# Gate/up by Strassen products: P4 - P5 seeded into a PSUM bank, P1 and P7 accumulated on it, neighbouring tiles interleaved

**Trace summary.** How to read it: one execution, slowest core, us unless ns; L and a number is a source line. 1 busy time by engine, 2 the same in 40 slices (tenths; PEclk the granted TensorE clock), 3 DMA queues, 4 the chain that set the end, 5 groups by cost and what they waited for, 6 DMA issues and landing times.

```text
span 4718.4 us, 69162 instructions; the slowest of 8 cores (4668.8 to 4718.4 us)
## 1 busy us (share of the span) xinstructions
PE 4636.3 (98%) x22224; PEld 2127.9 (45%) x22224; DVE 3168.4 (67%) x5223; ACT 977.7 (21%) x1639; POOL 68.7 (1%) x109
## 2 busy tenths in 40 slices
PE   7998999999999999999999999999999999999999
PEld 3443444444444444444444444544444444444444
DVE  3545657767677775776767775677676776567755
ACT  2111133111111104311111111421111111231111
POOL 1000000000000000000000000000000000000000
PEclk9998999999999999999999999999999999999999
DMA  9686454455553431545454343244545443334433
GB/s 145 150 188 196 113 152 151 153 170 164 173 164 132 163 104 59 175 159 179 156 183 155 131 160 92 75 166 157 174 157 174 156 147 134 108 97 143 160 140 131
DMA packets 245901, 693.98 MB, mean 147 GB/s; under 512 B 19504, under 2 KB 113712, under 8 KB 245296
## 3 DMA queue, kind: packets, MB, share of 16 engines
q10 hardware_dynamic: 82944, 469.27, 28.8%
q0 software_dynamic: 30864, 87.04, 9.6%
q1 hardware_dynamic: 131744, 133.25, 9.3%
HBM read 624.47 MB, written 118.49 MB: 157 GB/s over the span
## 4 chain that ended last, share of the span: by engine, by line
PE 93%; DMA 5%; DVE 1%; issue 1%; ACTq 0%; SPq 0%; ACT 0%; POOL 0%; DVEq 0%; POOLq 0%
PE BANK L741 42%; PE BANK L749 28%; PE BANK L702 14%; PE BANK L838 5%; PE BANK L715 4%; DMA RNG<-wgu_b 2%; DMA RNG<-wgu 1%; PE BANK L693 1%; PE BANK L680 1%; DMA xb<-XS 0%; DMA XS<-xb 0%; DMA wgu_b<-RNG 0%; DVE X L1218 0%; DMA X<-x 0%; SPq L561 0%
## 5 line engine op out<-in xcount | busy, mean ns | idle before, releaser
L741 PE MATMUL BANK<-U,RNG 128*128 128x512 bf16 x6960 | 1620.3, 380 | 3.0 <-ACT SG L924 2.2
L749 PE MATMUL BANK<-HW 128*128 128x512 bf16 x5952 | 1289.7, 379 | 0.0
L741 PEld LDWEIGHTS BANK<-U,RNG 128*128 128x128 bf16 x6960 | 680.3, 98 | 829.8 <-issue 21.2
L749 PEld LDWEIGHTS BANK<-HW 128*128 128x128 bf16 x5952 | 582.3, 98 | 702.3
L741 PE MATMUL BANK<-XN,RNG 128*128 128x512 bf16 x2784 | 716.1, 380 | 34.7 <-DVE U L1159 22.6
L702 PE MATMUL BANK<-XN,RNG 128*128 128x512 bf16 x3072 | 674.1, 379 | 0.0
L1218 DVE SCALAR_TENSOR_TENSOR X<-BANK,X 128x512 bf16<-128x512 f32 x512 | 342.0, 682 | 427.5 <-PE BANK L749 426.4
L917 ACT ACTIVATE U<-BANK 128x512 f32<-128x512 f32 x348 | 207.7, 597 | 1233.8 <-PE BANK L741 1232.8
L702 PEld LDWEIGHTS BANK<-XN,RNG 128*128 128x128 bf16 x3072 | 297.9, 98 | 347.4
L741 PEld LDWEIGHTS BANK<-XN,RNG 128*128 128x128 bf16 x2784 | 271.0, 98 | 368.6 <-issue 49.7
L1166 DVE TENSOR_TENSOR U<-U,BANK 128x512 f32<-128x512 f32 x348 | 239.4, 688 | 289.0 <-PE BANK L741 289.0
(11 more groups left out here) (76 smaller groups left out, 1905.1 us busy)
## 6 DMA issues: line engine op xcount, KB each, us to landing
RNG<-wgu_b ACTq DMA_DIRECT2D x348, 896.0 KB, 4.8
HW<-wd_b ACTq DMA_DIRECT2D x116, 768.0 KB, 11.0
xb<-XS SPq DMA_DIRECT2D x92, 512.0 KB, 3.7
XS<-xb SPq DMA_DIRECT2D x368, 128.0 KB, 4.1
o<-X POOLq DMA_DIRECT2D x15, 2048.0 KB, 10.9
RNG<-wvq_b ACTq DMA_DIRECT2D x56, 512.0 KB, 3.5
wgu_b<-RNG SPq DMA_DIRECT2D x24, 896.0 KB, 7.0
RNG<-wgu POOLq DMA_DIRECT2D x36, 512.0 KB, 10.7
```

The costliest lines, as they stand in the source:

```text
L741: mm = t.matmul(out, w[:, 128 * k:128 * (k + 1)], x, start=(k == 0 and CHAIN[j] == j), stop=(k == 3), skip_group_check=(CHAIN[j] != j))
L749: mm = t.matmul(bank(*group), H[:, T * i + 128 * c:T * i + 128 * (c + 1)], down_weights(f, hs)[:, D * i + 512 * n:D * i + 512 * (n + 1)], ...
```

**Starting point.**

| | kernel before |
|---|---|
| time, median of 3 runs | 4730.69 us (4723.16 to 4808.6) |
| time of the profiled execution: its span, slowest core (core 3) | 4718.4 us (cores 4668.8 to 4718.4) |
| granted TensorE clock, mean of each core | 0.996 to 0.999 |
| TensorE matmuls busy | 4636.3 us, 98% |
| VectorE busy | 3168.4 us, 67% |
| ScalarE busy | 977.7 us, 21% |
| DMA queue of weights: moved, share of 16 engines | 469.27 MB, 28.8% |
| chain that ended last | PE 93%, DMA 5%, DVE 1%, issue 1% |

**Task.**

```python
def ffn(x, w_gate, w_up, w_down):          # hidden 3072, int weights / 127
    h = silu(x @ wg.T) * (x @ wu.T)
    return h @ wd.T

x = x + 0.5 * ffn(layernorm(x))
q, v = x_n @ Wq.T, x_n @ Wv.T              # x_n = layernorm(x), 16 heads of 64
state = ema_scan(sigmoid(beta), v)
y = layernorm_affine(q * state) * silu(x_n @ Wg.T)
x = x + y @ Wo.T
x = x + 0.5 * ffn(layernorm(x))
```

**Patch.** P1 no longer has a bank of its own that starts from zero. VectorE writes P4 - P5 into that bank, and P1 is accumulated on it (C = P1 + P4 - P5), then P7 on that, which gives C11 in PSUM. ScalarE copies C to SBUF before P7 overwrites it, VectorE makes Z = C - P2 of the copy and C22 = P6 + Z; so three sums a tile on VectorE for five, four activations on ScalarE for three. The silu of C11 reads the PSUM bank. TensorE takes the products of neighbouring tiles interleaved: 5, 4 of tile m, then 7, 6 of tile m - 1, then 3, 1, 2 of tile m. The matmuls are the same in number and shape. ScalarE now issues a tile's refill after silu of C12, behind the down weights in the first tile.

```diff
@@ -54,11 +54,27 @@
 
-PRODUCTS = (5, 4, 1, 3, 2, 7, 6)
+FIRST = (5, 4)
+MIDDLE = (3, 1, 2)
+ENDING = (7, 6)
 CHAIN = {5: 5, 3: 5, 6: 5, 4: 4, 2: 4, 1: 1, 7: 1}
 
 W_BLOCK = {3: 0, 4: 1, 1: 2, 2: 3, 6: 4, 7: 5, 5: 6}
 X_SUM = {1: 0, 3: 1, 4: 2, 6: 3, 7: 4}
+
+
+def product_order():
+
+    for m in range(NM):
+        for j in FIRST:
+            yield m, j
+        if m:
+            for j in ENDING:
+                yield m - 1, j
+        for j in MIDDLE:
+            yield m, j
+    for j in ENDING:
+        yield NM - 1, j
 
 def ffn_groups(f):
...
@@ -147,14 +162,17 @@
 
     last = [-1] * 8
     banks, before, chain = [], [], {}
-    for no, (kind, _, _, _, j) in enumerate(GROUPS):
+    for no, (kind, f, hs, m, j) in enumerate(GROUPS):
         if kind == "prod" and CHAIN[j] != j:
-            b = chain[CHAIN[j]]
+            b = chain[(f, hs, m, CHAIN[j])]
             before.append(None)
         else:
             b = last.index(min(last))
             before.append(last[b] if last[b] >= 0 else None)
-            chain[j] = b
+            if kind == "prod":
+                chain[(f, hs, m, j)] = b
+                if j == 1:
+                    assert GROUPS[last[b]][0] not in ("turn", "yt", "yb")
         banks.append(b)
         last[b] = no
     return banks, before
...
@@ -204,8 +222,9 @@
 
 ITEMS = [name for name, _, _ in all_items()]
 ITEM_NO = {name: p for p, name in enumerate(ITEMS)}
-ITEM_START = [full(*first) for _, first, _ in all_items()]
 ITEM_END = [full(*end) for _, _, end in all_items()]
+ITEM_AT = [full("prod", *name[1:], 3) if first[0] == "prod" else full(*first)
+           for name, first, _ in all_items()]
 
 PLACE = []
 OWNER = []
...
@@ -267,7 +286,7 @@
 for _p in range(len(ITEMS)):
     if not is_cast(_p):
         _end = max(ITEM_END[q] for q in earlier(_p))
-        REFILL.setdefault(next(q for q in range(len(ITEMS)) if ITEM_START[q] > _end), []).append(_p)
+        REFILL.setdefault(next(q for q in range(len(ITEMS)) if ITEM_AT[q] > _end), []).append(_p)
 
 DOWN_CAST = [(0, 0), (0, 1), (1, 0)]
...
@@ -630,7 +648,7 @@
                 elif CHAIN[j] == 4:
                     t.wait_ge(h_out, gu_no(a, b, i, 0))
                 else:
-                    t.wait_ge(c11_out, STR_NO[(a, b, i)] + 1)
+                    t.wait_ge(sg1_out, STR_NO[(a, b, i)] + 1)
             elif kind == "gate":
                 t.wait_ge(silu_out, gu_no(a, b, i, j))
             elif kind == "up":
...
@@ -725,10 +743,10 @@
                 t.wait_ge(copy_out, n + 1)
             elif j == 6:
                 t.wait_ge(sg2_out, n + 1)
-            elif j == 2:
+            elif j in (1, 2):
                 t.wait_ge(e_out, n + 1)
             elif j == 7:
-                t.wait_ge(z_out, n + 1)
+                t.wait_ge(cp_out, n + 1)
             else:
                 bank_free(GROUP_NO[group])
             for k in range(4):
...
@@ -739,8 +757,8 @@
                 else:
                     x = XC[X_SUM[j]][:, 512 * k:512 * (k + 1)]
                 mm = t.matmul(out, w[:, 128 * k:128 * (k + 1)], x,
-                              start=(k == 0 and CHAIN[j] == j),
-                              stop=(k == 3), skip_group_check=(CHAIN[j] != j))
+                              start=(k == 0 and j in FIRST),
+                              stop=(k == 3), skip_group_check=(j not in FIRST))
             mm.then_inc(psum_full, 1)
 
         def down(group, i0, i1):
...
@@ -773,11 +791,11 @@
                         project_tile(("up", f, hs, m, g), p, u)
                 else:
                     t.wait_ge(xc_set, 5 * f)
-                    for m in range(NM):
+                    for m, j in product_order():
                         p = ITEM_NO[("t", f, hs, m)]
-                        have(p)
-                        for j in PRODUCTS:
-                            product(("prod", f, hs, m, j), p, u)
+                        if j == FIRST[0]:
+                            have(p)
+                        product(("prod", f, hs, m, j), p, u)
                 if (f, hs) in DOWN_CAST:
                     t.wait_ge(wd_cast, 64 * down_casts(f, hs))
                 else:
...
@@ -908,25 +926,49 @@
                     if m == 0:
                         load_down(f, hs)
 
-        def strassen_tile(f, hs, m):
+        plain = gu_no(1, 0, NM - 1, 1)
+
+        def copy_p5(f, hs, m):
             n = STR_NO[(f, hs, m)]
-            plain = gu_no(1, 0, NM - 1, 1)
             a.wait_ge(psum_full, full("prod", f, hs, m, 5))
             if n:
                 a.wait_ge(e_out, n)
             a.activation(P5, bank("prod", f, hs, m, 5), AF.Copy).then_inc(copy_out, 1)
-            refill("t", f, hs, m)
-            if m == 0:
-                load_down(f, hs)
+
+        def silu_c12(f, hs, m):
+            n = STR_NO[(f, hs, m)]
             a.wait_ge(psum_full, full("prod", f, hs, m, 3))
             a.wait_ge(h_out, max(plain, gu_no(f, hs, m, 1) - 4))
             o = 1024 + 512 * (n % 2)
             a.activation(SG[:, o:o + 512], bank("prod", f, hs, m, 3), AF.Silu,
                          scale=np32(1.0 / 127.0)).then_inc(sg2_out, 1)
-            a.wait_ge(c11_out, n + 1)
+
+        def copy_c(f, hs, m):
+            n = STR_NO[(f, hs, m)]
+            a.wait_ge(psum_full, full("prod", f, hs, m, 1))
+            if n:
+                a.wait_ge(z_out, n)
+            a.activation(CP, bank("prod", f, hs, m, 1), AF.Copy).then_inc(cp_out, 1)
+
+        def silu_c11(f, hs, m):
+            n = STR_NO[(f, hs, m)]
+            a.wait_ge(psum_full, full("prod", f, hs, m, 7))
             a.wait_ge(h_out, max(plain, gu_no(f, hs, m, 0) - 4))
             o = 512 * (n % 2)
-            a.activation(SG[:, o:o + 512], C11, AF.Silu, scale=np32(1.0 / 127.0)).then_inc(sg1_out, 1)
+            a.activation(SG[:, o:o + 512], bank("prod", f, hs, m, 7), AF.Silu,
+                         scale=np32(1.0 / 127.0)).then_inc(sg1_out, 1)
+
+        def strassen_tiles(f, hs):
+            for m in range(NM):
+                copy_p5(f, hs, m)
+                if m == 0:
+                    load_down(f, hs)
+                else:
+                    silu_c11(f, hs, m - 1)
+                silu_c12(f, hs, m)
+                refill("t", f, hs, m)
+                copy_c(f, hs, m)
+            silu_c11(f, hs, NM - 1)
 
         def ffn(s, k):
             f = 4 * s + k
...
@@ -1148,37 +1189,54 @@
                 if f == 0 and hs == 1 and m < 10:
                     first_norm_step(0, 1, m)
 
-        def strassen_tile(f, hs, m):
+        def seed_free(group):
+
+            kind, a, b, i, j = GROUPS[BEFORE[GROUP_NO[group]]]
+            if kind == "prod":
+                assert CHAIN[j] == 4
+                v.wait_ge(h_out, gu_no(a, b, i, 0))
+            elif kind == "down":
+                v.wait_ge(ffn_add, ffn_no(a, b, i, j, NC))
+            else:
+                assert kind == "wo"
+                v.wait_ge(wo_add, att_no(a, b, i, j))
+
+        def seed_c11(f, hs, m):
             n = STR_NO[(f, hs, m)]
-            h_no = gu_no(f, hs, m, 0)
-            prod = lambda j: bank("prod", f, hs, m, j)
             v.wait_ge(psum_full, full("prod", f, hs, m, 4))
             v.wait_ge(copy_out, n + 1)
-            if n:
-                v.wait_ge(c11_out, n)
-            v.tensor_tensor(E, prod(4), P5, ALU.subtract).then_inc(e_out, 1)
-            v.wait_ge(psum_full, full("prod", f, hs, m, 1))
-            v.wait_ge(e_out, n + 1)
-            v.wait_ge(h_out, h_no - 1)
-            v.tensor_tensor(Z, prod(1), E, ALU.add).then_inc(z_out, 1)
+            seed_free(("prod", f, hs, m, 1))
+            v.tensor_tensor(bank("prod", f, hs, m, 1), bank("prod", f, hs, m, 4), P5,
+                            ALU.subtract).then_inc(e_out, 1)
+
+        def sum_z(f, hs, m):
+            n = STR_NO[(f, hs, m)]
             v.wait_ge(psum_full, full("prod", f, hs, m, 2))
+            v.wait_ge(cp_out, n + 1)
+            v.wait_ge(h_out, gu_no(f, hs, m, 0) - 1)
+            v.tensor_tensor(Z, CP, bank("prod", f, hs, m, 2), ALU.subtract).then_inc(z_out, 1)
+
+        def make_h(f, hs, m):
+            n = STR_NO[(f, hs, m)]
+            v.wait_ge(sg1_out, n + 1)
+            v.tensor_tensor(H[:, T * m:T * m + 512], SG[:, 512 * (n % 2):512 * (n % 2 + 1)],
+                            bank("prod", f, hs, m, 2), ALU.mult).then_inc(h_out, 1)
+            v.wait_ge(psum_full, full("prod", f, hs, m, 6))
             v.wait_ge(z_out, n + 1)
-            v.tensor_tensor(Z, Z, prod(2), ALU.subtract).then_inc(zz_out, 1)
-            v.wait_ge(psum_full, full("prod", f, hs, m, 7))
-            if n:
-                v.wait_ge(sg1_out, n)
-            v.tensor_tensor(C11, prod(7), E, ALU.add).then_inc(c11_out, 1)
-            v.wait_ge(psum_full, full("prod", f, hs, m, 6))
-            v.wait_ge(zz_out, n + 1)
-            v.tensor_tensor(Z, prod(6), Z, ALU.add).then_inc(c22_out, 1)
-            v.wait_ge(sg1_out, n + 1)
```

(28 more changed lines are left out.)

**Predicted.** TensorE was taken to bound the gate/up tiles. 29 x 0.6 + 10 x 0.5, about 22 us, and some 8 us of refill waits led to a forecast of 4757 us, 0.5% slower, range 4730 to 4785.

**After the run.** Change in run time: +1.8%.

The changed kernel is slower: its time against the kernel before is 1.0182, 95% interval 1.0157 to 1.0206. Its runs took 4805.6, 4820.6 and 4824.4 us, beside 4723 to 4744 us before, some 86 us more. The prediction was 4757 us, 0.5% slower, with a range of 4730 to 4785.

The account below looks back on a forecast made before the run.

Parts of the forecast that it names:

- the seams: First and last tiles of the 29 gate/up sections, without a neighbour to interleave with: handoffs lose 0.6 us a section.
- TensorE bounds the tiles, and taking two sums off VectorE gains nothing: Gate/up tiles: all 28 matmuls stay, some 480 us of VectorE's busy time go, and the end does not move.
- Late VectorE, 10 times 0.5 us: Where VectorE is late from the down projection, TensorE waits for the subtraction a product earlier, up to 0.66 us more each.
- The wait there should grow by 1 to 2 us, some 8 us in all, and elsewhere the lead of three tiles, 18 us, covers it: Later refill issue: waits grow in the six sections where weights already arrive late, some 8 us in all, nowhere else.

**Why the prediction was wrong.**

**The main cause.** The change makes the kernel 1.8% slower mainly because, in the first tile of each of the 29 gate/up sections, the refill of the weight ring is now issued behind the four loads of down weights, 3 MB in the same queue. In a section of core 7 it landed 16.3 us after its issue where it had taken 5.2, and TensorE stood three tiles into the section (two in the sections that follow an attention-like block). The waits for ring weights rose from 3 to 54 us a core, and behind nine of the longer ones on core 7 TensorE's granted clock went to half for some microseconds of work. With this refill alone put back ahead, the changed kernel's ratio fell from 1.0182 to 1.0070 (1.0048 to 1.0091). With the down weights moved out of the way instead, to the sixth tile, the waits were 1.1 us and the kernel took about 0.4% more than the kernel before.

Balance of the 95 us that cores 4 to 7 took more: 51 are waits for ring weights; 17 the seams (29 times the sum of 0.39 and 0.19 us); 8 more waits for VectorE's subtraction, a mean over cores that differ by more than that. The 19 left over are put down to the clock, whose mean over these cores fell from 0.9975 to 0.9918 of full speed (0.57% of 4788 us is 27 us, part of it while TensorE stood anyway).

**TensorE bounds the tiles, and taking two sums off VectorE gains nothing: right.** VectorE's busy time fell by 447 us on core 7 (3167 to 2720; some 480 had been said), and a mid-section tile takes 6.04 us as it did.

**The seams, 0.6 us in each of 29 sections: right as far as measured.** In the section read in the timeline the first tile loses 0.39 us and the last 0.19. With the refill put back and the tiles not interleaved every tile has both gaps, 6.63 us for 6.04. No run prices the seams alone: with the ring waits gone, the mean span was 25 to 31 us above the kernel before, and that kernel's own cost, 23 us of waits for a copy behind the moved DMA issues, takes up most of it.

**Late VectorE, 10 times 0.5 us: of the right size by luck.** The mean rose by 8 us, but the cores of the changed kernel have 8 to 35 us in total each, so the agreement tells little.

**"The wait there should grow by 1 to 2 us, some 8 us in all, and elsewhere the lead of three tiles, 18 us, covers it": wrong, and this failed the prediction.** The term measured 51 us, with 19 us of clock put down to it. The prediction had named the cause, the first refill behind 3 MB of down weights, and then priced it from the wrong refill. The row it used was the second tile's refill, already behind the down weights and landing after 19.64 us. The one that moves is the first tile's, which had stood ahead of them. Its lead is also not 18 us: issued 3.44 us into the section (1019.04 against 1015.60) and needed 16.96 us into it, it has 13.5. A transfer of 16.3 us does not fit. That could be put together before the run. In the kernel before, a first refill, the down weights and the second refill, 4.75 MB in one queue, took 25.7 us to land (1020.1 to 1045.8). By that rate, an estimate, the 3.9 MB that end with the moved refill take 21 us and land near 1041, and its user is due about 17 us into the section, near 1036. It was counted for six sections because six waits showed before; on core 7 there were 21 waits after.

**The sum and the forecast differ a little.** 22 us and 8 us on the kernel before give 4761 us, and 4757 was forecast; these 4 us do not bear on the miss.

**Two parts were left out.** The interleaving runs a tile's first two products ahead of the neighbour's last two, so weights are needed over a microsecond earlier. In the kernel before, with the same order and lateness of the refills, the waits were 32 us; the other 21 us are put down to this. The moved refill took as long to land there as in the changed kernel (13.4 us in the mean of core 7 in both), which agrees, but no run changed the time of first use alone. And a wait can cost more than its length: 4.54 us of waiting cost another 2.6 through the clock.

**What to carry to other kernels.**

When a load is moved in program order, look at what it now stands behind in its queue, and price the load that moves: time of issue, time to landing behind what is ahead of it, and the time at which its first user can start, all from one section's timeline. Interleaving the work of neighbours hides a chain of handoffs (here 0.59 us a tile, about 188 us over the 319 tiles that have a neighbour), but it brings forward the first use of each tile's inputs, so the prefetch has to be checked again. Transfers that land close to the end of their lead are sensitive to it: with the same time to landing, a lead about 1.1 us shorter went with 21 waits of 50.7 us in all, for 11 waits of 30.4, on core 7. A long wait of TensorE can cost more than its length, since the clock may fall behind it: in the changed kernel 51 us of waits went with some 19 us more.

**What the runs showed of the hardware.**

VectorE writes its 128x512 f32 result to PSUM, with one operand from PSUM and one from SBUF, in 700 ns, for 684 to 692 ns when such a sum goes to SBUF. Matmuls accumulated on what it had written, and a tile of seven products still took 6.04 us. A loss of granted clock in the middle of a program had not been in the prediction at all. On core 7 it came behind waits of 2.50 to 5.34 us, while behind waits of 2.62 and 3.06 us in the same kernel the slices show 1.00 throughout. A load of 896 KB took 4.3 to 6.2 us to land ahead of four loads of 768 KB in its queue and 10.3 to 17.7 us behind them.
